# An attention and quantised feed-forward layer: the first score pass in the token loop, query copies on two engines, down weights in four groups

**Profile.** The page is one execution under the profiler, slowest core; times in us unless marked ns, Lnnn a source line. Parts: engine busy times, 40 slices in busy tenths (PEclk is TensorE's granted clock), DMA queues, the critical chain, the costliest instruction groups (busy, mean ns, idle before and its releaser), DMA issues.

```text
span 3463.5 us, 55228 instructions; the slowest of 8 cores (3428.3 to 3463.5 us)
## 1 busy us (share of the span) xinstructions
PE 3150.1 (91%) x15854; PEld 1288.6 (37%) x15854; DVE 2054.9 (59%) x2540; ACT 1862.4 (54%) x3051; POOL 1220.0 (35%) x798
## 2 busy tenths in 40 slices
PE   2569999999999999999989799999999996899999
PEld 1423333333333333333323344444444443344444
DVE  3678778787887887787875355555555553111111
ACT  3728777777777777676768345555555543000000
POOL 4166776657767666656653000000000000011110
PEclk7769999899999999898999899999999998999999
DMA  9933333233333222222261422222222223645453
GB/s 226 268 101 86 94 92 86 73 83 99 85 86 95 55 58 54 50 50 54 54 150 22 124 55 56 55 49 44 56 55 56 56 50 101 175 132 153 136 148 116
DMA packets 376474, 314.92 MB, mean 91 GB/s; under 512 B 295232, under 2 KB 319808, under 8 KB 376192
## 3 DMA queue, kind: packets, MB, share of 16 engines
q0 software_dynamic: 55152, 176.84, 17.9%
q1 hardware_dynamic: 304400, 117.76, 15.2%
q10 hardware_dynamic: 16640, 16.78, 1.7%
HBM read 240.42 MB, written 79.82 MB: 92 GB/s over the span
## 4 chain that ended last, share of the span: by engine, by line
PE 82%; ACT 5%; DMA 4%; issue 4%; DVE 2%; SPq 1%; ACTq 1%; POOL 0%; DVEq 0%; POOLq 0%
PE psF L579 16%; PE psF L567 13%; PE psF L610 12%; PE psF L653 12%; PE psF L619 11%; PE psF L529 9%; DMA arC<-Wg 2%; ACT arB L944 2%; PE psF L592 2%; PE psF L457 2%; PE psF L643 1%; PE psF L520 1%; DVE smf L733 1%; DMA arB<-Wq 1%; ACT arB L934 1%
## 5 line engine op out<-in xcount | busy, mean ns | idle before, releaser
L733 DVE TENSOR_REDUCE smf<-psF 128x2 f32<-128x1024 f32 x1024 | 1234.3, 1222 | 306.3 <-PE psF L529 282.9
L944 ACT ACTIVATE arB<-psF 128x512 bf16<-128x512 f32 x2048 | 1139.7, 601 | 413.8 <-PE psF L567 385.9
L567 PE MATMUL psF<-arB 128*128 128x512 bf16 (+1 forms) x2048 | 810.4, 401 | 9.7 <-ACT arB L944 7.9
L579 PE MATMUL psF<-arB 128*128 128x512 bf16 x2048 | 788.6, 405 | 31.0 <-ACT arB L944 20.4
L529 PE MATMUL psF<-arB 64*128 64x512 bf16 x2048 | 426.8, 412 | 83.8 <-ACT arB L873 62.8
L619 PE MATMUL psF<-arB 128*128 128x512 bf16 x2048 | 486.0, 381 | 7.8 <-DMA arB<-wuT_d 7.5
L610 PE MATMUL psF<-arA,arB 128*128 128x512 bf16 x2048 | 488.6, 382 | 1.7 <-ACT arB L934 1.7
L653 PE MATMUL psF<-arB,arA 128*128 128x512 bf16 x2048 | 452.8, 382 | 30.7 <-DMA arB<-wdT_d 27.6
L834 DVE TENSOR_TENSOR arC<-psF,arC 128x512 f32<-128x512 f32 x256 | 176.8, 691 | 420.7 <-PE psF L619 388.5
L1007 ACT ACTIVATE arC<-psF,smf 128x512 f32<-128x512 f32 x256 | 175.5, 686 | 415.9 <-PE psF L610 414.8
L1109 POOL TENSOR_SCALAR sw<-arC,smf 128x1024 bf16<-128x1024 f32 x96 | 356.9, 3718 | 15.2 <-DVE smf L716 10.5
(11 more groups left out here) (120 smaller groups left out, 2269.2 us busy)
## 6 DMA issues: line engine op xcount, KB each, us to landing
arC<-Wg POOLq DMA_DIRECT2D x64, 512.0 KB, 6.4
arC<-Wu POOLq DMA_DIRECT2D x64, 512.0 KB, 5.1
arC<-Wd POOLq DMA_DIRECT2D x64, 512.0 KB, 5.3
hqT_d<-p1b SPq DMA_DIRECT2D x32, 1024.0 KB, 8.5
arA<-hqT_d SPq DMA_DIRECT2D x32, 1024.0 KB, 7.4
arC<-x SPq DMA_DIRECT2D x32, 512.0 KB, 9.1
arC<-x POOLq DMA_DIRECT2D x32, 512.0 KB, 7.2
y<-arC POOLq DMA_DIRECT2D x32, 512.0 KB, 6.8
```

Of the source, the lines that this page charges most:

```text
L567: pe.matmul(bank(4 + g2 % 3), latE[half][0:rows, kt * 128:(kt + 1) * 128], qe(qb, p, half)[0:rows, :], start=True, stop=True).then_inc(*p_ ...
L579: pe.matmul(bank(7), latV[hu % 2][:, kt, :], pT[(32 * hu + kt) % 8], start=(kt == 0), stop=(kt == 31)).then_inc(*p_pv.up((hu, kt)))
L733: ve.tensor_reduce(mx[n % 2].rearrange("pp (x c) -> pp c x", c=8)[:, c, j * 2: j * 2 + 2], bank(slot_of(("p1", k1)), 2).rearrange("pp (h k ...
L944: ac.activation(pT[g2 % 8], bank(4 + g2 % 3), AF.Exp).then_inc(*a_exp.up(g2))
```

**Old kernel.**

| What | Measured |
|---|---|
| Times of three runs | 3461.57, 3751.24, 3700.03 us (median 3700.03) |
| Profiled execution, its time and span | 3465.06 us, 3463.5 us |
| Cores in it | 3428.3 to 3463.5 us |
| TensorE busy | 3150.1 us, 91% of the span |
| VectorE, ScalarE busy | 2054.9 us (59%), 1862.4 us (54%) |
| Chain of waits, share of the span | TensorE 82%, ScalarE 5%, DMA 4%, issue 4%, VectorE 2% |
| DMA share, 0 to 100 us and 100 to 200 us | 0.95, 0.76 |
| Mean granted TensorE clock, 500 to 700, 700 to 1000, 1000 to 1300, 1300 to 1600 us | 0.89, 0.94, 0.96, 0.89 |
| The same from 2200 to 2800 us | 1.00 |

**Task.**

```python
xn = layernorm(x)                                     # x: 8 x 4096 x 1024
# attention, 8 heads of 256, keys and values from a latent of 64
q = xn @ Wq.T ; lat = xn @ Wkv_down.T ; k = lat @ Wk_up.T ; v = lat @ Wv_up.T
attn = softmax(q k^T / 16) v ; attn = attn @ Wo.T     # every token sees all 4096
# feed-forward, inner size 4096; ternary weights, activations rounded to 8 bits
gate = silu(bitlinear(x, w_gate)) ; up = bitlinear(x, w_up)
out = x + attn + bitlinear(gate * up, w_down)         # the feed-forward's x is xn
```

**Change tried.** The queries of pairs 0, 1 and 2 and the 32 score tiles of pair 0 with their maxima move into the token loop, each chunk's four tiles at the iterations after its latents. They use two pairs of PSUM banks, so the transposes of the token loop have two banks in place of four. The position loop has 64 positions fewer: P2_LAG is 20, and `p1` starts with pair 1. The copy of a pair's queries out of PSUM, two ScalarE instructions three positions after the product, becomes one ScalarE instruction two positions after it and one VectorE instruction. The down weights are loaded in four groups of inner columns, each as soon as the last token tile's up product has read that part of arB, with the first tiles of the down loop's other inputs loaded earlier into other buffers. The down product takes its 32 inner blocks in the order of these groups, and the last tile's transposes come after the first down product.

```diff
+    plan += [(10 + n // 2, 7, ("q", n)) for n in range(3)]
+    for c, it in enumerate((13, 15, 17, 20, 24, 28, 32, 36)):
+        plan += [(it + j // 2, 8, ("p1", j * 8 + c)) for j in range(4)]
...
-P2_LAG = 64 + 20
+P2_LAG = 20
 POS = 64 * 32 + P2_LAG + 40
 ABS_AT = {abs_at(j): j for j in range(32, NW)}
 HEAD_AT = P2_LAG + 62
-XQ_AT = POS - 22
-WG_AT = {1900 + 4 * i: i for i in range(8)}
+XQ_AT = POS - 12
+WG_AT = {1840 + 4 * i: i for i in range(8)}
...
-        hqt = [arA[:, b * 4096:(b + 1) * 4096] for b in (0, 1)]
-        uto = [arA[:, 8192 + b * 512: 8192 + (b + 1) * 512] for b in (0, 1)]
+        hqt = [sw[:, 0:4096], arA[:, 0:4096]]
+        def uto(tc):
+            return xqr[:, 0:512] if tc == 0 else arA[:, 8192 + (tc % 2) * 512: 8704 + (tc % 2) * 512]
+        def wd_load(e, m, half):
+            e.wait_ge(*p_up.at((NTC - 1, 2 * m + 1)))
+            e.dma_start(
+                out=arB[:, 0:32768].rearrange("pp (c g n) -> pp g c n", g=4, n=D)[:, m, half * 4:(half + 1) * 4, :],
+                in_=wdT_d.rearrange("(c g pp) n -> pp g c n", g=4, pp=128)[:, m, half * 4:(half + 1) * 4, :],
+            ).then_inc(*d_wd[2 * m + half].up(0, 16))
...
-            return 4 + use_of[e] % 4
+            return 4 + use_of[e] % 2
+        first = [e for it in range(PRO) for e in by_iter[it] if e[0] == "p1"]
+        def first_slot(e):
+            return 2 + 4 * (first.index(e) % 2)
...
-        for n in range(2, 32):
-            misc_at.setdefault(64 * (n - 2) + 23, []).append(("q", n))
+        for n in range(3, 32):
+            misc_at.setdefault(64 * (n - 3) + 23, []).append(("q", n))
         for n in range(32):
-            misc_at.setdefault(64 * (n + 1) + 7, []).append(("bias", n))
+            misc_at.setdefault(64 * n + 7, []).append(("bias", n))
...
-            if g % 2 == 0 and g < 2048:
-                ring.append(("p1", g // 2))
+            if g % 2 == 0 and g < 1984:
+                ring.append(("p1", g // 2 + 32))
...
             if e[0] == "q":
-                return a_misc.at(e)
-            return v_misc.at(e)
+                return [a_misc.at(e), v_misc.at(e)]
+            return [v_misc.at(e)]
...
+                if tc == NTC - 1:
+                    sp.wait_ge(*v_xq.at(NTC - 1))
+                    hqt_load(0)
+                    for m in range(3):
+                        wd_load(sp, m, 0)
...
+            def first_scores(e):
+                u = first.index(e)
+                j, c = divmod(e[1], 8)
+                if u >= 2:
+                    pe.wait_ge(*v_max.at(first[u - 2][1]))
+                elif u == 0:
+                    pe.wait_ge(*g_own.at("zero"))
+                    pe.wait_ge(*a_q.at(2))
+                pe.wait_ge(*a_lat.at(c))
+                for half in range(2):
+                    r = half * LR
+                    m = pe.matmul(bank(first_slot(e) + half), qe(0, 0, half)[r:r + LR, j * 128:(j + 1) * 128],
+                                  latE[half][r:r + LR, c * 512:(c + 1) * 512], start=True, stop=True)
+                m.then_inc(*p_s1.up(e[1]))
...
-                for n in range(2):
-                    for ic in range(32):
-                        if tc == 0 and ic % 8 == 0:
-                            pe.wait_ge(*d_wd[n * 4 + ic // 8].at(0))
-                        m = pe.matmul(bank(4 * b + n), hqt[b][:, ic * 128:(ic + 1) * 128],
-                                      arB[:, ic * D + n * 512: ic * D + (n + 1) * 512], start=(ic == 0), stop=(ic == 31))
...
+                for gr in range(4):
+                    for n in range(2):
+                        for c in range(8):
+                            ic = 4 * c + gr
+                            if tc == 0 and n == 0 and c % 4 == 0:
+                                pe.wait_ge(*d_wd[2 * gr + c // 4].at(0))
+                            m = pe.matmul(bank(4 * b + n), hqt[b][:, ic * 128:(ic + 1) * 128],
+                                          arB[:, ic * D + n * 512: ic * D + (n + 1) * 512],
+                                          start=(ic == 0), stop=(ic == 31))
...
-                if e[0] == "bias":
+                if e[0] == "q":
+                    qb, p = divmod(e[1], 4)
+                    i = ve.tensor_copy(qe(qb, p, 1)[LR:128, :], bank(b)[LR:128, :])
...
-                for e in misc_at.get(g - 3, []):
+                for e in misc_at.get(g - 2, []):
                     if e[0] == "q":
+                        qb, p = divmod(e[1], 4)
                         ac.wait_ge(*p_misc.at(e))
-                        queries_out(e[1], slot_of(e)).then_inc(*a_misc.up(e))
+                        ac.activation(qe(qb, p, 0)[0:LR, :], bank(slot_of(e))[0:LR, :], AF.Copy).then_inc(*a_misc.up(e))
...
+                    if tc == NTC - 1 and isl in (2, 4, 6):
+                        wd_load(ac, isl // 2 - 1, 1)

```

More of the change, by code:

```diff
@@ L307, in emptied @@
             if e[0] == "p1":
-                return v_max.at(e[1])
+                return [v_max.at(e[1])]
             if e[0] == "mean":
-                return v_own.at(("bvec", e[1]))
+                return [v_own.at(("bvec", e[1]))]
             if e[0] == "q":
-                return a_misc.at(e)
-            return v_misc.at(e)
+                return [a_misc.at(e), v_misc.at(e)]
+            return [v_misc.at(e)]
         def sync_program(sp):
@@ L349, in sums_round @@
                     *d_r3.up(hu, 16))
-            for hu in range(63):
+            for hu in range(62):
                 sums_round(hu)
@@ L356, in sync_program @@
             xf_load(1)
+            sums_round(62)
             sp.wait_ge(*p_pv.at((63, 31)))
@@ L364, in sync_program, with hqt_load @@
             sums_round(63)
+            def hqt_load(tc):
+                if tc >= 2:
+                    sp.wait_ge(*p_down.at(tc - 2))
+                elif tc == 0:
+                    sp.wait_ge(*d_hs.at(NTC - 3))
+                sp.dma_start(out=hqt[tc % 2].rearrange("pp (c t) -> pp c t", t=128),
+                             in_=hqT_d.rearrange("(c pp) t -> pp c t", pp=128)[:, :, tc * 128:(tc + 1) * 128]).then_inc(
+                    *d_hqt[tc % 2].up(tc, 16))
             for tc in range(NTC):
@@ L370, in sync_program @@
                     xf_load(tc + 2)
+                if tc == NTC - 1:
[3 more added lines that the diff above has]
+                        wd_load(sp, m, 0)
                 if tc >= 1:
                     hq_store(tc - 1)
[L375 to L382, removed]
-            sp.wait_ge(*d_hs.at(NTC - 2))
[L384 to L390, removed]
+            wd_load(sp, 3, 0)
+            sp.wait_ge(*d_hs.at(NTC - 2))
+            hqt_load(1)
             hq_store(NTC - 1)
-            hqt_load(1)
             sp.wait_ge(*d_hs.at(NTC - 1))
@@ L401, in bank_wait @@
                 u = use_of[e]
-                if u >= 4:
-                    own, name = uses[u - 4]
+                if u >= 2:
+                    own, name = uses[u - 2]
                     pe.wait_ge(*own.at(name))
@@ L474, in outs, with first_queries @@
                 m.then_inc(*p_m.up(r))
+            def first_queries(n):
+                if n == 0:
+                    pe.wait_ge(*v_tr.at(("xn", 3)))
+                    pe.wait_ge(*a_w.at(NH - 1))
+                elif n == 2:
+                    pe.wait_ge(*a_q.at(0))
+                queries(n, 2 + n % 2).then_inc(*p_q.up(n))
+            def first_scores(e):
+                u = first.index(e)
+                j, c = divmod(e[1], 8)
+                if u >= 2:
+                    pe.wait_ge(*v_max.at(first[u - 2][1]))
[8 more added lines that the diff above has]
+                m.then_inc(*p_s1.up(e[1]))
             for it in range(PRO):
                 for e in by_iter[it]:
-                    if e[0] == "w":
+                    if e[0] == "q":
+                        first_queries(e[1])
+                    elif e[0] == "p1":
+                        first_scores(e)
+                    elif e[0] == "w":
                         absorbed(e[1])
@@ L485, in tensor_program @@
                         turned(e)
-            pe.wait_ge(*v_tr.at(("xn", 3)))
-            pe.wait_ge(*a_w.at(NH - 1))
-            for n in range(2):
-                queries(n, 2 + n).then_inc(*p_q.up(n))
             pe.wait_ge(*a_lat.at(7))
@@ L499, in shared @@
                 if turn[e] >= 2:
-                    pe.wait_ge(*emptied(ring[turn[e] - 2]))
+                    for w in emptied(ring[turn[e] - 2]):
+                        pe.wait_ge(*w)
                 if e[0] == "q":
@@ L524, in shared @@
                     qb, p = divmod(n, 4)
-                    if i == 0 and n >= 2:
-                        pe.wait_ge(*a_misc.at(("q", n)))
+                    if i == 0 and n >= 3:
+                        for w in emptied(("q", n)):
+                            pe.wait_ge(*w)
                     for half in range(2):
@@ L536, in rows_turned @@
                 if tc == 0:
-                    pe.wait_ge(*emptied(ring[-2]))
```

(67 more changed lines are left out.)

**Effect.** Change in run time: -4.7%.

The changed kernel takes 3301.26 us (median of four runs, 3299.18 to 3301.95), a ratio of 0.953 to the kernel before, with an interval of 0.9507 to 0.9553: 4.7% faster. The profiled execution went from a span of 3463.5 us to 3299.4 us, so 164.1 us are to be found.

The account below looks back on a forecast made before the run. TensorE bounds the position and down loops; the token loop waits on DMA first. Head -35, query copies -30, clock -60 and down weights -32 us sum to -157 on 3465 us: 3308 us, range 3240 to 3400 us.

Parts of the forecast that it names:

- head term: Start of the position loop: 41 us of positions go, the token loop's end stretches 5 to 10 us; net about -35 us.
- clock term: Position loop: with gaps half as long most falls of TensorE's clock go, -60 us of about 100 us, least certain.
- Gap term: Position loop: score tiles' 62.8 us wait for ScalarE's second query copy halves, -30 us.
- Down term: Down product: earlier loads and another order hide most of the 27.6 us weights' wait and some 9 us of transposes, -32 us.
- The way to the other side: Token loop: 32 maxima hold up every tile, VectorE's copies keep the clock falling; 80 us lost against 70 gained, 3475 us.

**Why the prediction met the time, and where it was wrong.**

The main cause of the 4.7% is the position loop's copy of each pair's queries out of PSUM. Put into the kernel before by itself, the new copies brought a ratio of 0.9631; the whole change with the old copies put back brought 0.9859. The copies shorten the time for which TensorE stands at each pair from 2.08 to 0.89 us, and at the shorter gap TensorE's clock seldom falls: 112.0 us lost to the lower clock became 20.0, and idle time in the loop went from 103.3 to 69.2 us.

Three steps of the forecast failed: it put the work that moves in between the token tiles at nothing (the head term), it sized the clock term too low, and it did not say that the median of the kernel before is no base for its sum.

- **Gap term: right.** The forecast said that one copy fewer and one position earlier would halve a wait of 62.8 us, for 30 us. The wait became 25.8 us, and the loop's idle time fell by 34 us.
- **Clock term: right mechanism, too small.** It was put at 60 of about 100 us, the least certain term; 92 of 112 us came back, 80.5 of them as busy time of TensorE. The forecast's step "with gaps half as long most falls should go" was sized too low: with both copies left on ScalarE and only started one position earlier, the gaps were 1.38 us, and already then only 6 of 29 were followed by a fall.
- **Which half of the edit did it: not said in the forecast.** Starting the copies one position earlier, both still on ScalarE, took 99.8 us off the loop (90.0 by the medians of the eight cores); VectorE's share took off 25.2 (22.5).
- **Head term: wrong, forecast 35 us, measured 17 (22 by the medians).** The 41 us of positions came (42.1). The step that failed is that only the last chunk's score tiles and maxima "stretch the token loop's end by some 5 to 10 us", while 3.58 us of queries leave it. The end itself was forecast about right: from the last tile's normalisation to the position loop's first score tile 5.6 us came on top, the queries that left already taken off (medians 13.3 and 18.9 us). What the sum put at nothing is what stands between the tiles ahead of that. The 24 maxima there, at 1.2 us each in order on VectorE, hold up the statistics of the next token tile: 10.3 us (84.6 to 94.9), and these are gone (84.3) when the maxima take 32 of 512 columns. The queries of the first three pairs, which the forecast counted as leaving, cost 5.0 us where they went (9.3 to 14.3 us between the 11th and the 13th tile's normalisation on ScalarE, which also copies them out); with the short maxima these stay (14.5). With two transpose banks alone, in the kernel before, the loop's end did not move (191.1 against 190.4 us). The three stretches make up the 20 us of the medians (medians of parts add up only roughly); the slowest cores show 25.1, because the one of the kernel before comes 4 us ahead of its median. From 98 us to the position loop's first score tile ScalarE's square root waits 20.2 us for VectorE, against 1.3 us before. The rows name VectorE's reciprocal; what the square root needs last in the kernel is the same tile's statistics, right ahead of it on VectorE. ScalarE's waits in that stretch (line, waited for, us in total, times, longest), first before, then after:

```profile
ACT arC L915 <- DMA arC<-Wg: 14.2, 7, 4.1
...
ACT smf L881 <- DVE smf L671: 1.3, 2, 0.7
```

```profile
ACT smf L936 <- DVE smf L721: 20.2, 12, 2.9
...
ACT arC L976 <- DMA arC<-Wg: 0.8, 2, 0.6
```

  So in that stretch ScalarE's wait for the weights' DMA has become one for VectorE, whose busy time from 98 to 190 us rose from 50.06 to 72.50 us.
- **Down term: about right.** 32 us were forecast for earlier loads and another order of the down product; 28.2 (23.7 by the medians) came between the last up product and the end. No run has this part by itself. The weights' wait became 12.4 us from 27.6, not nothing. In the timeline TensorE waits twice in the first down product, the second time for the last group:

```profile
2784.91 8.44 PE L702 MATMUL psF<-arB,sw 128*128 128x512 bf16 x32 [6.78 <-DMA arB<-wdT_d]
2798.98 6.47 PE L702 MATMUL psF<-arB,sw 128*128 128x512 bf16 x16 [5.63 <-DMA arB<-wdT_d]
```

- **The way to the other side** (maxima holding up every tile for a loss of 80 us, and VectorE's copies delaying the maxima so that the clock falls as often) came in its first half only, at 10.3 of the 20 us by which the token loop's end moved. VectorE is busy 1321.43 of 1549.60 us in the loop, and at the pair shown its copy is done before ScalarE's.
- **The sum and its base.** 3308 us were forecast and 3301.26 measured; that they are so near is luck, because two errors cancel: the head gave 18 us less than said, the loop 25 us more (114.6 against 30 and 60). The base matters as well: the sum started from the profiled execution's 3465 us, and 3308 of that is 0.955, close to the measured 0.953. The table of times ahead of the forecast has a median of 3700.03 us; against it the same 3308 us reads as 0.894, a gain of 10.6%, more than twice the measured one. As a change against that median the forecast is wrong: nothing in the sum explains 392 us, and the forecast named its base, 3465 us, without saying that the median was no base for it.

**What to carry to other kernels.**

A short wait that comes once a period can cost more than its own length when TensorE's clock falls after it: here 29 waits of 2.08 us, 60 us in all, went with 112.0 us lost to the lower clock. Put the granted clock in stretches of some us beside the waits before pricing one. Where TensorE waits for a copy, look first at what stands ahead of the copy in its engine's order: starting it one position earlier, behind one exponential fewer, was worth 90.0 us here (median of the eight cores), giving half of it to a second engine 22.5. Work that moves into a stage which waits on DMA is free only if no engine there runs its instructions ahead of the next tile's first step: 32 maxima and three pairs' queries cost 20 us here. Before explaining a few us of a stage, compare the medians of the cores: the first score tile's start differs by 7.5 us between the cores of one run.

**What the runs showed of the hardware.**

The clock's response to the gap's length was steeper than expected: with 29 gaps of 2.08 us in the kernel before and of 2.09 us with the old copies put back in the changed one, 112.0 and 125.9 us were lost to the lower clock; with 29 gaps of 1.38 us (both copies on ScalarE, one position earlier) 30.5 us, with 0.85 to 0.89 us (one copy on VectorE) 18.5 and 20.0 us. So in the changed kernel the first 0.7 us off the gap gave back 95 us, the next 0.5 us about 10. A fall can last for over 10 us, as in the changed kernel with the old query copies put back, where one gap of 3.01 us, the longest, ends at 1095.32 us (length, busy time of PE, PEld, DVE, ACT and POOL with instructions, granted clock, DMA share, GB/s):

```profile
1090.00:1095.00 5.00, 2.31 (x11) 0.68 (x9) 1.23 (x1) 3.91 (x8) 4.79 (x3) 0.91 0.03 5
1095.00:1100.00 5.00, 4.68 (x12) 1.11 (x12) 2.45 (x2) 1.96 (x4) 4.97 (x4) 0.50 0.63 200
1100.00:1105.00 5.00, 5.00 (x14) 1.24 (x13) 2.53 (x3) 2.24 (x5) 4.79 (x3) 0.50 0.02 10
1105.00:1110.00 5.00, 5.00 (x25) 2.06 (x25) 3.24 (x4) 2.76 (x6) 0.62 (x2) 0.73 0.09 27
```

At 0.50 fewer than half as many matmuls stand in 5 us (12 and 14, against 30 in the stretch after a gap without a fall in the changed kernel), although TensorE reads as busy for 4.68 and 5.00 us of them. The Trainium skill (TensorE: Matmul & The Clock Gate, Part 1, What's actually happening) says that the gate which follows the engine's activity has two levels, 1.2 and 2.4 GHz, and none between. The trace agrees: a stretch that lies wholly in a fall reads 0.50, and one without a fall 1.00.

All eight cores can run dense matmuls at the upper level: in the feed-forward loop of the kernel before, from 2200 to 2800 us, TensorE is busy for 588.57 to 592.37 of 600 us on each of them, with a granted clock of 1.00.
